# Half-precision routing in batches of eight columns, with the probabilities carried in the token rows

## The chip, the cores and the metric

The kernel runs on one core of a Trainium2 chip. The metric is the device time of one execution in microseconds. The kernel before has a median of 1599.21 us over three runs (1596.06 to 1600.52).

## What is computed

64 sequences of 128 tokens (N = 8192 tokens), each token a row of 256 numbers. First a windowed cross attention, then a mixture of experts in which each token goes to 2 of 8 experts, with at most 2560 tokens for one expert:

```python
x = x + tanh(g_xattn[0]) * xattn(layernorm(x), ctx_1024, ...)     # 16 heads, window of 16
x = x + tanh(g_ffn[0]) * ffn(layernorm(x), w_g, c_fc, c_proj)

# ffn, on xf = layernorm(x) as 8192 rows of 256:
logits = xf @ w_g.T                                     # 8192 x 8
top_logits, top_idx = top_k(logits, 2)
router_probs = softmax(top_logits)
pos = cumsum(one_hot of the choices, all first choices ahead of all second ones)
rank = pos - 1 at the chosen expert;  valid = rank < 2560
buf[top_idx, rank] += xf * valid                        # the rows of each expert, in order
h = square(relu(buf @ c_fc[expert]))                    # 256 -> 1024
expert_out = h @ c_proj[expert]                         # 1024 -> 256
out = sum over the two choices of expert_out[top_idx, rank] * router_probs * valid
```

## The kernel before

Three stages follow one another, each a block of programs for all five engines with a barrier at its end.

The attention stage runs over the 64 sequences. It writes three things to DRAM: the attention's result (`out`), the normalised rows for the experts (`xn_rows`, 256 floats a row, L306), and the expert weights split into f16 high and low parts (`w_split`, one piece a sequence). The router's logits stay in SBUF (`logits`, 128 partitions x 64 sequences x 8 experts).

The routing stage (`route_and_experts`, L952 to L1153) turns the logits into tables. Column t of the 128 token columns (KT = 2 choices x 64 sequences) holds 128 tokens, one a partition. VectorE picks the first and second expert (L1043 to L1058) and computes the probabilities (L1060 to L1063). TensorE counts, with a triangular matrix (L1126), with totals for each expert and column (L1129), and with the offsets of all earlier columns (L1133 to L1137). VectorE waits for the totals (L1066) and for the sums (L1070), and computes each choice's slot: `hi` is the block of 128 slots, one of ST = 142, `lo` the place in it. `passed` and `e_of` (L1084, L1088) give the expert of each of the NT = 71 tiles of 256 rows (`etab`).

Then comes a loop over the 128 columns, with a ring of NB = 8 buffers, that inverts the map from token to slot. For one column, VectorE makes two comparisons in f32, `at_row` (128 columns against `lo`) and `at_col` (142 columns against `hi`) (L1106, L1107). GpSimd multiplies `at_row` by the token number (L1004), ScalarE by the probability (L1022), and TensorE adds the two products with `at_col` to two PSUM tables (L1142, L1144). `hot_done` tells GpSimd and ScalarE that a column is there, `tok_done` and `prob_done` tell TensorE, `hot_used` gives a buffer back. Behind the loop VectorE copies the tables out: `idx_all`, the row number of each slot, and `p_all`, its probability (L1116 to L1119).

SyncE's queue loads expert 0's weights (2 MB) in the routing stage (L950, L999) and the other seven in the expert stage, each waiting for the one ahead (L1193 to L1196).

The expert stage goes over 71 tiles of 256 rows. VectorE stages the indices and the probabilities of tile t+2 (`stage`, L1353, L1354, behind a wait for the scatter of tile t-2); GpSimd gathers the rows by indirect DMA two tiles ahead (L1207); TensorE transposes them (L1280) and runs the two layers in four steps of 512 hidden columns (L1299, L1313), with the first matrix product of a tile waiting for its expert's weights (`w_in`, L1292); ScalarE and VectorE make relu, square and the f16 low parts (L1259 to L1263, L1364, L1367); ScalarE scales the result by the probability (`p_st`, L1249), and GpSimd scatters it with addition into `out` (L1217).

## Time and profile before

| | before |
|---|---|
| median of three runs, us | 1599.21 |
| the profiled execution, us | 1599.14 |
| its span, us | 1597.3 |
| TensorE busy, us (share) | 1403.9 (88%) |
| VectorE busy | 1095.7 (69%) |
| ScalarE busy | 926.4 (58%) |
| GpSimd busy | 761.7 (48%) |

PE is TensorE's matrix products, PEld its weight loads, DVE VectorE, ACT ScalarE, POOL GpSimd, SP SyncE. A span is the time from the first to the last instruction of the execution. The share of busy time is an average over three stages with different limits, so it is read by stage. In a row of the timeline, an instruction's start and duration come first, and behind it in brackets the idle time of its engine and what ended it.

### The profile page before, as it was taken

What the parts mean: (1) busy time and instruction counts of PE and PEld (TensorE: products, weight loads), DVE (VectorE), ACT (ScalarE), POOL (GpSimd) and SP (SyncE); (2) the same over time, 40 slices, a digit from 0 to 9 for tenths busy, and PEclk for the clock granted to TensorE, in tenths of its full rate; (3) what the DMA queues carried; (4) which work ended last, traced back from release to release, by engine and by line L of the source; (5) the groups of instructions that cost most, each with busy time, mean ns of one, the idle gap of its engine ahead of it and who ended that gap; (6) DMA issues with size and microseconds to landing.
All of it is one profiled execution on the core that took longest, in us unless ns stands there. A gap on an engine that the chain in (4) does not pass through costs nothing. (4 is left out here: it accounts for less than half of the span.)

```text
span 1597.3 us, 49206 instructions
## 1 busy us (share of the span) xinstructions
PE 1403.9 (88%) x16250; PEld 1185.2 (74%) x16251; DVE 1095.7 (69%) x2254; ACT 926.4 (58%) x1686; POOL 761.7 (48%) x878
## 2 busy tenths in 40 slices
PE   3888888888888788669799999999999999999996
PEld 1566666666666566559688898888888889888885
DVE  4788888888888888769555555555555555555553
ACT  2566666667676767427455555555555555555553
POOL 2444444444454545227545454544545445454454
PEclk9899999999999999859899999999999999999998
DMA  3344344443444434500383332323233232232322
GB/s 130 100 118 120 114 119 117 118 117 117 117 121 118 117 117 122 150 10 0 134 280 60 48 49 43 51 46 48 46 46 50 46 49 47 45 49 46 49 46 40
DMA packets 94581, 134.16 MB, mean 84 GB/s; under 512 B 11056, under 2 KB 72656, under 8 KB 93456
## 3 DMA queue, kind: packets, MB, share of 16 engines
q1 hardware_dynamic: 67024, 94.86, 19.9%
q0 software_dynamic: 27456, 37.77, 14.7%
q8 instruction: 86, 1.41, 0.4%
q14 instruction: 15, 0.12, 0.0%
HBM read 73.61 MB, written 52.69 MB: 79 GB/s over the span
## 5 line engine op out<-in xcount | busy, mean ns | idle before, releaser
L1299 PE MATMUL pe_h<-xe_T,we_sb 128*128 128x256 f16 x3408 | 420.2, 273 | 12.4 <-issue 10.1
L1313 PE MATMUL pe_y<-we_sb,h_hl 128*128 x3408 | 418.2, 273 | 1.4 <-DVE h_hl L1367 1.4
L1364 DVE TENSOR_TENSOR sq_sb<-r_sb 128x512 f32<-128x512 f32 x284 | 195.9, 690 | 317.9 <-ACT r_sb L1259 310.2
L1299 PEld LDWEIGHTS pe_h<-xe_T,we_sb 128*128 x3408 | 332.5, 98 | 57.2 <-issue 18.0
L1313 PEld LDWEIGHTS pe_y<-we_sb,h_hl 128*128 128x128 f16 x3408 | 332.7, 98 | 40.2 <-issue 1.7
L1207 POOL DMA_INDIRECT rows_in<-xn_rows,idx_st x146 | 147.9, 1013 | 369.7 <-PE pe_x L1280 315.2
L1217 POOL DMA_INDIRECT out_rows<-y_sb,idx_st x142 | 246.2, 1734 | 46.8 <-issue 43.1
L1259 ACT ACTIVATE r_sb<-pe_h 128x512 f32<-128x512 f32 x284 | 167.6, 590 | 162.4 <-PE pe_h L1299 161.3
L1367 DVE TENSOR_TENSOR h_hl<-sq_sb,h_hl 128x512 f16<-128x512 f32 x284 | 196.6, 692 | 23.0 <-ACT h_hl L1263 3.6
L1263 ACT ACTIVATE h_hl<-r_sb 128x512 f16<-128x512 f32 x284 | 179.0, 630 | 21.2 <-ACT r_sb L1259 3.4
L1249 ACT ACTIVATE y_sb<-pe_y,p_st 128x256 f32<-128x256 f32 x142 | 67.2, 473 | 176.3 <-PE pe_y L1313 165.8
L855 DVE TENSOR_TENSOR osb<-ps_p,rinv 32x256 f32<-32x256 f32 x256 | 107.3, 419 | 29.9 <-PE ps_p L656 26.3
L625 PE MATMUL ps_p<-cst,es 128*128 128x128 f32 x512 | 72.0, 286 | 54.1 <-DVE osb L855 39.1
L625 PEld LDWEIGHTS ps_p<-cst,es 128*128 128x128 f32 x512 | 57.3, 145 | 77.1 <-DVE osb L855 58.7
L375 POOL TENSOR_TENSOR wp_s<-wp_raw,wp_s 128x512 f16<-128x512 f32 x64 | 74.2, 1159 | 68.4 <-ACT wp_s L490 68.4
L832 DVE TENSOR_TENSOR pT<-ps_p,pT 128x512 f16<-128x512 f32 x128 | 81.8, 678 | 30.1 <-ACT pT L508 29.8
L480 ACT ACTIVATE xn<-x,shift,rstd 128x256 f32<-128x256 f32 x64 | 38.4, 600 | 88.7 <-POOL shift L400 88.5
L615 PEld LDWEIGHTS ps_s<-kT,qd 64*128 64x128 f16 x3072 | 80.1, 95 | 12.2 <-issue 12.2
L615 PE MATMUL ps_s<-kT,qd 64*128 64x48 f16 x3072 | 87.0, 183 | 0.0
L508 ACT ACTIVATE pT<-ps_p 128x512 f16<-128x512 f32 x128 | 69.6, 590 | 27.0 <-PE ps_p L625 26.7
L472 ACT ACTIVATE es<-es 128x768 f32<-128x768 f32 x64 | 53.6, 838 | 49.3 <-DVE es L826 49.3
L1004 POOL TENSOR_TENSOR tok_row<-at_row,tokv 128x128 f32<-128x128 f32 x128 | 54.5, 439 | 53.8 <-DVE at_col L1107 52.9
(151 smaller groups left out, 2250.5 us busy)
## 6 DMA issues: line engine op xcount, KB each, us to landing
wp_raw<-in_w SPq DMA_DIRECT2D x64, 256.0 KB, 4.2
w_split<-wp_s SPq DMA_DIRECT2D x64, 256.0 KB, 3.1
we_sb<-w_split SPq DMA_DIRECT2D x8, 2048.0 KB, 8.3
xg<-in_x SPq DMA_DIRECT2D x18, 512.0 KB, 5.9
cg<-in_ctxT SPq DMA_DIRECT2D x18, 512.0 KB, 6.7
out_rows<-x SPq DMA_DIRECT2D x64, 128.0 KB, 2.5
xn_rows<-xn SPq DMA_DIRECT2D x64, 128.0 KB, 1.7
vw<-vw SPq DMA_DIRECT2D x32, 192.0 KB, 2.7
```

What stands on the lines that cost most here:

```text
L615: i = pe.matmul(bank[:, par * 4 + c * 2 + j, 0:KW], qd[rows, g, a, c, blk].rearrange("p v s -> p (v s)"), kT[rows, g, w, c, b, qb * QB:qb ...
L625: i = pe.transpose(ps_p[:, n // 4, (n % 4) * P:(n % 4 + 1) * P], es[:, r % 2, 2 * n:2 * n + 2].rearrange("p a s -> p (a s)"), ident)
L832: dve.tensor_tensor(pT[:, 1, 4 * h:4 * h + 4], ps_p[:, h].rearrange("p (b n) -> p b n", n=P), pT[:, 0, 4 * h:4 * h + 4], ALU.subtract).the ...
L855: i = dve.tensor_tensor(osb[rows], o[rows, :, v * HD:(v + 1) * HD], rinv[rows].rearrange("p j x h -> p (j x h)").unsqueeze(2).to_broadcast ...
L1207: pool.indirect_dma_start(rows_in[:, b, s], None, xn_rows, bass.IndirectOffsetOnAxis(ap=idx_st[:, q, s:s + 1], axis=0)).then_inc(g_in[b], 16)
L1217: pool.indirect_dma_start(out, bass.IndirectOffsetOnAxis(ap=idx_st[:, q, s:s + 1], axis=0), y_sb[:, b, s], None, compute_op=ALU.add).then_ ...
L1259: act.activation(r_sb[:, c % 2], ps_h[:, c % 2], ACT.Relu, scale=1.0 / WS).then_inc(relu_done, 1)
L1263: act.activation(h_hl[:, c % HR, 0], r_sb[:, c % 2], ACT.Square).then_inc(h_hi, 1)
L1299: i = pe.matmul(ps_h[:, c % 2, half * MT:(half + 1) * MT], weights(v, w, ci * F + f * P, P), xT[:, b, a, ci], start=(ci == 0 and w == 0 an ...
L1313: i = pe.matmul(ps_y[:, b, s, 0:D], h_hl[:, c % HR, a, half * MT + s * P:half * MT + (s + 1) * P], weights(v, w, at, D), start=(c == 0 and ...
L1364: dve.tensor_tensor(sq_sb[:, c % 2], r_sb[:, c % 2], r_sb[:, c % 2], ALU.mult).then_inc(sq_done, 1)
L1367: dve.tensor_tensor(h_hl[:, c % HR, 1], sq_sb[:, c % 2], h_hl[:, c % HR, 0], ALU.subtract).then_inc(h_lo, 1)
```

## The change

The routing is the same, in other forms:

- The one-hot choices, the triangular matrix, the totals and the offsets are bf16 (ScalarE converts the constants at the stage's beginning).
- The loop goes over 16 batches of 8 columns with two buffers. VectorE makes two comparisons for a batch, of 8x142 and of 8x128 results, in f16, with both operands repeated by broadcast. GpSimd multiplies the 8x142 by a number for the column, ScalarE multiplies each 142 of them by a number for the token, and TensorE makes one product a column, with 284 columns.
- The probabilities aren't sent through the loop. Each row of `xn_rows` gets 16 more floats (DX = 272), of which the first two are the two probabilities of the token; SyncE's queue writes them in one DMA between the loads of experts 1 and 2. All eight weight loads are issued in the routing stage, and TensorE waits for all of them once, behind the first tile's transposes.
- In the expert stage VectorE multiplies the two probabilities of a gathered row by a choice (`pick`) and adds them (`scale_rows`); the staged copy of `p_all` goes.
- `passed`, `e_of` and `etab` stand behind the loop. The table gives a column and a token number for each slot, from which six operations make row number and choice.

```diff
-        xn_rows = nc.dram_tensor("xn_rows", [N + TRASH, D], F32, kind="Internal").ap()
+        xn_rows = nc.dram_tensor("xn_rows", [N + TRASH, DX], F32, kind="Internal").ap()
...
-                    sp.dma_start(xn_rows[bass.ds(row, S), :], xn2[:, b]).then_inc(xn2_out[b], 16)
+                    sp.dma_start(xn_rows[bass.ds(row, S), 0:D], xn2[:, b]).then_inc(xn2_out[b], 16)
...
-    p_all = sb("p_all", [P, ST + SPARE])
+    pick = sb("pick", [P, ST + SPARE, TOPK])
...
-        oh = sr("oh", [P, TOPK, B, E])
+        oh = sr("oh", [P, TOPK, B, E], BF16)
+        trib, oneb = sr("trib", [P, P], BF16), sr("oneb", [P, P], BF16)
...
-        prob = sr("prob", [P, TOPK, B])
-        tot = sr("tot", [P, E])
-        tot_rows = sr("tot_rows", [P, E, P])
+        prob = sr("prob", [P, B, DX - D])
+        tot = sr("tot", [P, E], BF16)
+        tot_rows = sr("tot_rows", [P, E, P], BF16)
...
-        at_row = sr("at_row", [P, NB, P])
-        tok_row, prob_row = sr("tok_row", [P, NB, P]), sr("prob_row", [P, NB, P])
-        at_col = sr("at_col", [P, NB, ST])
+        lo_h, hi_h, col_h = sr("lo_h", [P, KT], F16), sr("hi_h", [P, KT], F16), sr("col_h", [P, KT], F16)
+        at_row, at_one = sr("at_row", [P, 2, NB, P], F16), sr("at_one", [P, 2, NB, ST], F16)
+        at_col = sr("at_col", [P, 2, NB, 2, ST], F16)
...
+        def batches(eng, step):
+            for q in range(2):
+                step(q, q)
+            with eng.Fori(0, KT // NB // 2 - 1) as i:
+                for b in range(2):
+                    step(2 * i + 2 + b, b)
+        def spread(ap, q, wide):
+            return ap[:, bass.ds(q * NB, NB)].unsqueeze(2).to_broadcast([P, NB, wide])
...
         @block.sync
         def _(sp):
             load_expert(sp, 0)
+            load_expert(sp, 1)
+            sp.wait_ge(prob_done, 2)
+            sp.dma_start(xn_rows[0:N, D:DX].rearrange("(t p) c -> p t c", p=P), prob[:, :, :]).then_inc(prob_out, 16)
+            for e in range(2, E):
+                load_expert(sp, e)
+            sp.wait_ge(prob_out, 16)
         @block.gpsimd
         def _(pool):
-            def token_row(t, j):
-                pool.tensor_tensor(tok_row[:, j], at_row[:, j], tokv[:, bass.ds(t, 1)].to_broadcast([P, P]), ALU.mult).then_inc(tok_done, 1)
-            for j in range(NB):
-                pool.wait_ge(hot_done, j + 1)
-                token_row(j, j)
-            with pool.Fori(1, KT // NB) as q:
-                for j in range(NB):
-                    pool.wait_ge(hot_used, NB * q - NB + j + 1)
-                    pool.wait_ge(hot_done, NB * q + j + 1)
-                    token_row(NB * q + j, j)
+            pool.memset(prob[:, :, :], 0.0).then_inc(zero_done, 1)
+            pool.tensor_scalar(col_h[:, :], cst[:, C_I128:C_I128 + KT], -float(KT), None, ALU.add).then_inc(zero_done, 1)
+            pool.wait_ge(zero_done, 2)
+            def kt_col(q, b):
+                pool.wait_ge(hot_done, q + 1)
+                pool.tensor_tensor(at_col[:, b, :, 0], at_one[:, b], spread(col_h, q, ST), ALU.mult).then_inc(col_done, 1)
+            batches(pool, kt_col)
...
         @block.scalar
         def _(act):
+            act.activation(trib[:, :], cst[:, C_TRI:C_TRI + P], ACT.Copy)
+            act.activation(oneb[:, :], cst[:, C_ONE:C_ONE + P], ACT.Copy).then_inc(wide_done, 1)
+            act.activation(i128[:, :], cst[:, C_I128:C_I128 + P], ACT.Copy)
+            act.activation(ist[:, :], cst[:, C_I160:C_I160 + ST], ACT.Copy).then_inc(wide_done, 1)
             act.wait_ge(dlt_done, 1)
             act.activation(ex[:, :], dlt[:, :], ACT.Exp).then_inc(exp_done, 1)
-            def weight_row(t, j):
-                act.activation(prob_row[:, j], at_row[:, j], ACT.Copy, scale=pval[:, bass.ds(t, 1)]).then_inc(prob_done, 1)
-            for j in range(NB):
-                act.wait_ge(hot_done, j + 1)
-                weight_row(j, j)
-            with act.Fori(1, KT // NB) as q:
+            def token_cols(q, b):
+                act.wait_ge(hot_done, q + 1)
                 for j in range(NB):
-                    act.wait_ge(hot_used, NB * q - NB + j + 1)
-                    act.wait_ge(hot_done, NB * q + j + 1)
-                    weight_row(NB * q + j, j)
+                    act.activation(at_col[:, b, j, 1], at_one[:, b, j], ACT.Copy, scale=tokv[:, bass.ds(NB * q + j, 1)]).then_inc(tok_done, 1)
+            batches(act, token_cols)
...
+            dve.wait_ge(zero_done, 1)
+            dve.tensor_scalar(prob[:, :, 0], inv[:, :], gtanh[:, 1:2], 1.0 / WS, ALU.mult, ALU.mult).then_inc(prob_done, 1)
+            dve.wait_ge(prob_done, 1)
+            dve.tensor_tensor(prob[:, :, 1], prob[:, :, 0], ex[:, :], ALU.mult).then_inc(prob_done, 1)
...
-            dve.tensor_tensor(passed[:, :, :], cst[:, C_TILE:C_TILE + NT].unsqueeze(2).to_broadcast([P, NT, E]),
-                              last[:, :].unsqueeze(1).to_broadcast([P, NT, E]), ALU.is_ge)
...
-            dve.tensor_reduce(e_of[:, :], passed[:, :, :], AX, ALU.add)
...
-            def hot(t, j):
-                dve.tensor_scalar(at_row[:, j], cst[:, C_I128:C_I128 + P], lo_f[:, bass.ds(t, 1)], None, ALU.is_equal)
-                dve.tensor_scalar(at_col[:, j], cst[:, C_I160:C_I160 + ST], hi_f[:, bass.ds(t, 1)], None, ALU.is_equal).then_inc(hot_done, 1)
-            for j in range(NB):
-                hot(j, j)
-            with dve.Fori(1, KT // NB) as q:
-                for j in range(NB):
-                    dve.wait_ge(hot_used, NB * q - NB + j + 1)
-                    hot(NB * q + j, j)
+            then(dve.tensor_scalar(hi_h[:, :], hi_f[:, :], -1.0, None, ALU.add))
+            dve.wait_ge(wide_done, 2)
+            def hot(q, b):
+                if not isinstance(q, int):
+                    dve.wait_ge(hot_used, q - 1)
+                dve.tensor_tensor(at_one[:, b], ist[:, :].unsqueeze(1).to_broadcast([P, NB, ST]), spread(hi_h, q, ST), ALU.is_equal).then_inc(hot_done, 1)
+                dve.tensor_tensor(at_row[:, b], i128[:, :].unsqueeze(1).to_broadcast([P, NB, P]), spread(lo_h, q, P), ALU.is_equal).then_inc(row_done, 1)
+            batches(dve, hot)
+            then(dve.tensor_tensor(passed[:, :, :], cst[:, C_TILE:C_TILE + NT].unsqueeze(2).to_broadcast([P, NT, E]),
+                                   last[:, :].unsqueeze(1).to_broadcast([P, NT, E]), ALU.is_ge))
+            dve.memset(pick[:, ST:ST + SPARE, :], 0.0)
+            then(dve.tensor_reduce(e_of[:, :], passed[:, :, :], AX, ALU.add))
+            dve.tensor_copy(idx_all[:, ST:ST + SPARE], cst[:, C_PB + ST:C_PB + ST + SPARE])
+            dve.tensor_scalar(etab[:, :], e_of[:, :], float(E - 1), None, ALU.min)
             dve.wait_ge(table_ps, 1)
-            dve.tensor_copy(p_all[:, 0:ST], ps_tab[:, 1, 0:ST])
-            dve.memset(p_all[:, ST:ST + SPARE], 0.0)
-            dve.tensor_tensor(idx_all[:, 0:ST], ps_tab[:, 0, 0:ST], cst[:, C_PB:C_PB + ST], ALU.add)
-            dve.tensor_copy(idx_all[:, ST:ST + SPARE], cst[:, C_PB + ST:C_PB + ST + SPARE])
+            dve.tensor_scalar(late[:, :], ps_tab[:, 0:ST], -float(B), None, ALU.is_lt)
+            then(dve.scalar_tensor_tensor(out=spot[:, :], in0=ps_tab[:, 0:ST], scalar=float(S), in1=cst[:, C_PB:C_PB + ST], op0=ALU.mult, op1=ALU.add))
+            dve.tensor_copy(pick[:, 0:ST, 0], late[:, :])
+            then(dve.scalar_tensor_tensor(out=spot[:, :], in0=late[:, :], scalar=float(N), in1=spot[:, :], op0=ALU.mult, op1=ALU.add))
+            dve.tensor_scalar(pick[:, 0:ST, 1], late[:, :], -1.0, 1.0, ALU.mult, ALU.add)
+            dve.tensor_tensor(idx_all[:, 0:ST], spot[:, :], ps_tab[:, ST:2 * ST], ALU.add)
...
-                pe.matmul(ps_pre[:, k], cst[:, C_TRI:C_TRI + P], oh[:, k].rearrange("p t e -> p (t e)"), start=True, stop=False)
+                pe.matmul(ps_pre[:, k], trib[:, :], oh[:, k].rearrange("p t e -> p (t e)"), start=True, stop=False)
             for e in range(E):
-                i = pe.matmul(ps_tot[:, e:e + 1], oh[:, :, :, e].rearrange("p k t -> p (k t)"), cst[:, C_ONE:C_ONE + 1], start=True, stop=True)
+                i = pe.matmul(ps_tot[:, e:e + 1], oh[:, :, :, e].rearrange("p k t -> p (k t)"), oneb[:, 0:1], start=True, stop=True)
...
-            def place(n, j, first, last):
-                pe.wait_ge(tok_done, n)
-                pe.matmul(ps_tab[:, 0, 0:ST], tok_row[:, j], at_col[:, j], start=first, stop=last)
-                pe.wait_ge(prob_done, n)
-                return pe.matmul(ps_tab[:, 1, 0:ST], prob_row[:, j], at_col[:, j], start=first, stop=last)
-            for j in range(NB):
-                place(j + 1, j, j == 0, False).then_inc(hot_used, 1)
-            with pe.Fori(1, KT // NB - 1) as q:
+            def place(q, b):
+                pe.wait_ge(row_done, q + 1)
+                pe.wait_ge(col_done, q + 1)
                 for j in range(NB):
-                    place(NB * q + j + 1, j, False, False).then_inc(hot_used, 1)
-            for j in range(NB):
-                i = place(KT - NB + j + 1, j, False, j == NB - 1)
+                    pe.wait_ge(tok_done, NB * q + j + 1)
+                    i = pe.matmul(ps_tab[:, 0:2 * ST], at_row[:, b, j], at_col[:, b, j].rearrange("p a n -> p (a n)"),
+                                  start=isinstance(q, int) and q == 0 and j == 0, stop=isinstance(q, int) and q == KT // NB - 1 and j == NB - 1)
+                return i
...
-    rows_in = sb("rows_in", [P, 2, SUB, D])
+    rows_in = sb("rows_in", [P, 2, SUB, DX])
+    p_two = sb("p_two", [P, SUB, 2])
...
-        for e in range(1, E):
-            sp.wait_ge(w_in, 16 * e)
-            load_expert(sp, e)
...
-                pe.wait_ge(w_in, 16 * v + 16)
...
+        pe.wait_ge(w_in, 16 * E)
...
-            cols = bass.ds(t * SUB, SUB)
-            dve.tensor_copy(p_st[:, q], p_all[:, cols])
-            dve.tensor_copy(idx_st[:, q], idx_all[:, cols]).then_inc(staged, 1)
+            dve.tensor_copy(idx_st[:, q], idx_all[:, bass.ds(t * SUB, SUB)]).then_inc(staged, 1)
+        def scale_rows(t, b, q):
+            dve.tensor_tensor(p_two[:, :, :], rows_in[:, b, :, D:D + 2], pick[:, bass.ds(t * SUB, SUB)], ALU.mult).then_inc(p_mul, 1)
+            dve.wait_ge(p_mul, t + 1)
+            dve.tensor_reduce(p_st[:, q], p_two[:, :, :], AX, ALU.add).then_inc(p_done, 1)
...
+                    scale_rows(t + 1, 1 - b, (q + 1) % RING)
...
```

## Rows read from the trace of the kernel before

**Rows 1.** Busy us of each engine in two stages, then granted clock, DMA share, GB/s.

```profile
705.77:778.76 72.99, 71.93 (x512) 67.51 (x512) 71.58 (x257) 51.36 (x128) 54.50 (x128) 0.95 0.00 0
779.90:791.00 11.10, 1.12 (x4) 0.72 (x4) 1.07 (x5) 0.60 (x1) 4.10 (x4) 0.55 0.83 296
```

**Rows 2.** What TensorE waited for, 860 to 1560: us in total, times, longest.

```profile
PE pe_h L1299 <- issue: 10.1, 16, 0.7
```

**Rows 3.** Timeline of counting and offsets; last, the page's group of f16 weight loads.

```profile
683.07 0.23 DVE L1063 TENSOR_TENSOR prob<-prob,ex 128x64 f32<-128x64 f32 x1
683.30 3.75 PE L1129 MATMUL ps_tot<-cst,oh 128*128 128x1 f32 x16
687.16 0.17 DVE L1067 COPY tot<-ps_tot 128x8 f32<-128x8 f32 x1 [3.87 <-PE ps_tot L1129]
688.56 7.07 PE L1136 MATMUL ps_pre<-cst,tot_rows 128*128 128x64 f32 x32
...
L1299 PEld LDWEIGHTS pe_h<-xe_T,we_sb 128*128 x3408 | 332.5, 98 | 57.2 <-issue 18.0
```

**Rows 4.** Timeline: the two operations on the tiles' experts.

```profile
700.46 0.75 DVE L1084 TENSOR_TENSOR passed<-cst,last 128x568 f32<-128x568 f32 x1
...
702.70 0.75 DVE L1088 TENSOR_REDUCE e_of<-passed 128x71 f32<-128x568 f32 x1
```

**Rows 5.** Groups by line, VectorE: busy us, mean ns, idle before.

```profile
L1083 DVE TENSOR_TENSOR own_base<-oh,base 128x1024 f32<-128x1024 f32 x1 | 1.2, 1218 | 0.0
```

**Rows 6.** Groups by line, ScalarE in the loop.

```profile
L1022 ACT ACTIVATE prob_row<-at_row,pval 128x128 f32<-128x128 f32 x128 | 51.4, 402 | 44.6 <-DVE at_col L1107 39.7 <-issue 2.3 <-PE ps_tab L1144 1.5
```

**Rows 7.** Groups by line, GpSimd: products and sums with a repeated operand.

```profile
L1004 POOL TENSOR_TENSOR tok_row<-at_row,tokv 128x128 f32<-128x128 f32 x128 | 54.5, 439 | 53.8 <-DVE at_col L1107 52.9 <-PE ps_tab L1144 0.8
L345 POOL TENSOR_TENSOR xb<-xg,gbo 128x1024 f32<-128x1024 f32 x16 | 37.7, 2353 | 0.1
```

**Rows 8.** Timeline of VectorE and GpSimd, 13 to 17; then line L352, min/median/max ns.

```profile
13.07 1.75 DVE L771 SCALAR_TENSOR_TENSOR w_hl<-w_raw,w_hl 128x1536 f16<-128x1536 f32 x1
14.39 2.41 POOL L352 TENSOR_TENSOR xT_hl<-full,xT_hl 128x1024 f16<-128x1024 f32 x1 [6.24 <-ACT full L434]
14.74 2.21 DVE L773 COPY bv_rep<-bv_p 128x256 f32<-128x256 f32 x1
...
L352 POOL TENSOR_TENSOR xT_hl<-full,xT_hl x16: 2127/2134/2411, 14.4 to 606.3; 128x1024 f16<-128x1024 f32 x16
```

**Rows 9.** Timeline of the loop: VectorE ahead of and inside GpSimd's products.

```profile
756.28 0.28 DVE L1107 TENSOR_SCALAR at_col<-cst,hi_f 128x142 f32<-128x142 f32 x1
...
756.33 0.85 POOL L1004 TENSOR_TENSOR tok_row<-at_row,tokv 128x128 f32<-128x128 f32 x2 [0.26 <-DVE at_col L1107]
...
756.49 0.42 DVE L1106 TENSOR_SCALAR at_row<-cst,lo_f 128x128 f32<-128x128 f32 x1
```

**Rows 10.** Timeline: the table's first copy, and the first tile's transposes.

```profile
778.76 0.30 DVE L1116 COPY p_all<-ps_tab 128x142 f32<-128x142 f32 x1 [1.41 <-PE ps_tab L1144]
...
788.17 1.12 PE L1280 MATMUL pe_x<-cst,rows_in 128*128 128x128 f32 x4 [9.45 <-DMA rows_in<-xn_rows,idx_st]
```

**Rows 11.** DMA queues (packets, MB, share of 16 engines): 673 to 700, 9 to 10, whole.

```profile
q1 hardware_dynamic: 144, 2.10, 21.0%
...
q1 hardware_dynamic: 671, 0.12, 64.8%
...
q0 software_dynamic: 27456, 37.77, 14.7%
```

**Rows 12.** Timeline: output copies of three tiles, and VectorE's wait between.

```profile
828.45 1.07 ACT L1249 ACTIVATE y_sb<-pe_y,p_st 128x256 f32<-128x256 f32 x2 [2.36 <-PE pe_y L1313]
...
832.44 0.17 DVE L1353 COPY p_st<-p_all 128x2 f32 x1 [5.55 <-DMA out_rows<-y_sb,idx_st]
...
841.91 1.07 ACT L1249 ACTIVATE y_sb<-pe_y,p_st 128x256 f32<-128x256 f32 x2 [2.53 <-PE pe_y L1313]
...
852.83 1.07 ACT L1249 ACTIVATE y_sb<-pe_y,p_st 128x256 f32<-128x256 f32 x2 [2.36 <-PE pe_y L1313]
```

More of the change, by code:

```diff
@@ L48 @@
 SPARE = 2 * SUB
+DX = D + 16
 CE = DC * F + FC * D
@@ L267, in _ @@
             sp.wait_ge(init_pool, 1)
-            for rows in (xn_rows, out):
+            for rows, wide in ((xn_rows, DX), (out, D)):
                 sp.dma_start(rows[N:N + TRASH, :].rearrange("(t p) d -> p t d", p=P),
-                             zrow[:, :].unsqueeze(1).to_broadcast([P, SUB, D])).then_inc(zero_out, 16)
+                             zrow[:, 0:wide].unsqueeze(1).to_broadcast([P, SUB, wide])).then_inc(zero_out, 16)
             for n in range(2):
@@ L971, in route_and_experts @@
         passed, e_of = sr("passed", [P, NT, E]), sr("e_of", [P, NT])
-        own_base, tbase = sr("own_base", [P, KT, E]), sr("tbase", [P, KT])
+        own_base, tbase = sr("own_base", [P, KT, E], BF16), sr("tbase", [P, KT])
         slot_f = sr("slot_f", [P, KT])
@@ L1061, in _ @@
             then(dve.reciprocal(inv[:, :], den[:, :]))
-            then(dve.tensor_scalar(prob[:, 0], inv[:, :], gtanh[:, 1:2], 1.0 / WS, ALU.mult, ALU.mult))
-            then(dve.tensor_tensor(prob[:, 1], prob[:, 0], ex[:, :], ALU.mult))
+            dve.wait_ge(zero_done, 1)
+            dve.tensor_scalar(prob[:, :, 0], inv[:, :], gtanh[:, 1:2], 1.0 / WS, ALU.mult, ALU.mult).then_inc(prob_done, 1)
+            dve.wait_ge(prob_done, 1)
+            dve.tensor_tensor(prob[:, :, 1], prob[:, :, 0], ex[:, :], ALU.mult).then_inc(prob_done, 1)
             dve.wait_ge(tot_ps, 1)
@@ L1094, in _ @@
             then(dve.tensor_copy(hi_f[:, :], hi_i[:, :]))
-            dve.tensor_copy(lo_f[:, :], lo_i[:, :])
+            dve.tensor_copy(lo_h[:, :], lo_i[:, :])
             dve.tensor_copy(tr_f[:, :], tr_i[:, :])
             then(dve.scalar_tensor_tensor(out=hi_f[:, :], in0=hi_f[:, :], scalar=1.0, in1=valid_t[:, :], op0=ALU.add, op1=ALU.mult))
-            dve.tensor_scalar(hi_f[:, :], hi_f[:, :], -1.0, None, ALU.add)
             dve.tensor_tensor(tokv[:, :], cst[:, C_TOK:C_TOK + KT], tr_f[:, :], ALU.subtract)
-            then(dve.tensor_tensor(pval[:, :], prob[:, :, :].rearrange("p k t -> p (k t)"), valid_t[:, :], ALU.mult))
@@ L1136, in _ @@
                     i = pe.matmul(ps_pre[:, k].rearrange("p (t e) -> p t e", e=E)[:, :, e], tot_rows[:, e],
-                                  cst[:, C_TRI + k * B:C_TRI + (k + 1) * B], start=False, stop=(e == E - 1))
+                                  trib[:, k * B:(k + 1) * B], start=False, stop=(e == E - 1))
             i.then_inc(sums_ps, 1)
-            def place(n, j, first, last):
-                pe.wait_ge(tok_done, n)
-                pe.matmul(ps_tab[:, 0, 0:ST], tok_row[:, j], at_col[:, j], start=first, stop=last)
-                pe.wait_ge(prob_done, n)
-                return pe.matmul(ps_tab[:, 1, 0:ST], prob_row[:, j], at_col[:, j], start=first, stop=last)
-            for j in range(NB):
-                place(j + 1, j, j == 0, False).then_inc(hot_used, 1)
-            with pe.Fori(1, KT // NB - 1) as q:
-                for j in range(NB):
-                    place(NB * q + j + 1, j, False, False).then_inc(hot_used, 1)
-            for j in range(NB):
-                i = place(KT - NB + j + 1, j, False, j == NB - 1)
+            def place(q, b):
+                pe.wait_ge(row_done, q + 1)
+                pe.wait_ge(col_done, q + 1)
+                for j in range(NB):
+                    pe.wait_ge(tok_done, NB * q + j + 1)
+                    i = pe.matmul(ps_tab[:, 0:2 * ST], at_row[:, b, j], at_col[:, b, j].rearrange("p a n -> p (a n)"),
+                                  start=isinstance(q, int) and q == 0 and j == 0, stop=isinstance(q, int) and q == KT // NB - 1 and j == NB - 1)
+                return i
+            nb = KT // NB
+            for q in range(2):
+                place(q, q).then_inc(hot_used, 1)
+            with pe.Fori(0, nb // 2 - 2) as n:
+                for b in range(2):
+                    place(2 * n + 2 + b, b).then_inc(hot_used, 1)
+            for b in range(2):
+                i = place(nb - 2 + b, b)
             i.then_inc(table_ps, 1)
```

23 lines of the change are left out of this document (15 added, 8 removed).

## The prediction

> **What bounds the kernel now.** I read the stage table first (busy time of each engine in windows of time). In the routing stage the loop over the 128 token columns takes 72.99 us, with VectorE busy for 71.58 of them, and between its end and the first expert tile lie 11 us in which TensorE has 1.12 us of work [rows 1]. Then the waits of TensorE: in 700 us of the expert stage it waits 10.1 us in all, only on its own issue [rows 2]. So the expert stage is bound by TensorE, and no saving on another engine there moves the end. Ahead of it, every us of the routing stage delays the whole expert stage; it is a serial prefix. Last the timeline of the routing stage, for who waits for whom.
>
> The profiled execution took 1599.14 us, 1.84 more than its span of 1597.3; the median shown is 1599.21, so the sum made on the span needs no other correction.
>
> **The parts ahead of the loop.** The triangular, count and offset products change from f32 to half precision. In the trace each f32 product is two records: the eight count products are 16 records in 3.75 us, the sixteen offset products 32 records in 7.07 us, 0.22 us a record [rows 3]. With the product of the totals ahead of them (two more records) that is 7.5 us. Half precision needs one record for each product. At the same 0.22 us a record the 17 products cost 3.7 us; at the 98 ns that an f16 weight load takes in the expert stage [rows 3] they cost 1.7. I take 2.1, near the f16 row, since the form is the same and only the clock may be lower: 5.4 us gone (3.8 to 5.8). The count products then end at about 683.1, before VectorE has finished its probabilities (683.07 + 0.23), so the copy of the totals moves from 687.16 to 683.4: 3.75 us gone, after which VectorE's own chain is late. In VectorE's chain behind it, the comparison `passed` and its reduction, 0.75 us each with 0.1 of it under the next operation, move behind the loop: 1.3 us [rows 4]. The other operations keep one f32 or PSUM operand and stay. Conversions on ScalarE and the clearing of `prob` on GpSimd start at the block's beginning, beside VectorE's selection of the two experts; I charge 0.2 us for GpSimd getting in VectorE's way. Sum: the loop starts 10.3 us earlier, at about 695.5.
>
> **The loop.** 128 columns become 16 batches of 8. Each batch costs
> - VectorE: two comparisons, 8x142 = 1136 and 8x128 = 1024 results. The nearest row is `own_base`, also two SBUF inputs, one repeated, 1024 results: 1.22 us [rows 5]. Against `passed`, 568 results in 0.75, the slope is 1.03 ns a result, so 1.05 of the 1.22 are elements and 0.17 is fixed. Half precision could halve the slope; the nearest row is of this form at full price, and I take it: 1.17 + 0.17 between the two + 1.05 = 2.39 us. Low end 1.3.
> - ScalarE: eight scaled copies. One of 128 columns took 402 ns [rows 6]; 142 columns 0.41; so 3.3 and a wait, 3.5 us.
> - GpSimd: one multiplication of 1136 elements with a repeated operand. 1024 elements took 2.35 us with an operand repeated over four rows [rows 7], and 2.13 for a plain subtraction with f16 out [rows 8]; for 1136 that is 2.6 and 2.4 us; I take 2.6, the one with a repeated operand. Low end 1.9, high end, at the 439 ns for 128 of the multiplication that it replaces [rows 7], 3.9 us.
> - TensorE: eight products of 284 columns, at most 0.24 us each at the lower clock: 1.9 us.
>
> If these ran side by side, ScalarE would pace the loop at 3.5 us. They don't, as three rows near the start show: a two-input VectorE operation runs 13.07 to 14.82 unhindered; a GpSimd subtraction begun at 14.39 takes 2.41 us, against a median of 2.13, and ends 1.98 after VectorE's end; a VectorE copy of only 256 elements begun at 14.74 takes 2.21 us and ends 0.15 after GpSimd [rows 8]. They wait for each other's whole instruction. The loop of before has the same pattern: a VectorE comparison takes 0.28 us when it begins ahead of GpSimd's pair of products and 0.42 when it begins inside, ending 0.16 behind the first of the two (756.33 + half of 0.85) [rows 9].
>
> The Trainium skill, "SBUF — State Buffer", section "SBUF: two separate sides", says the same of VectorE operations with two SBUF inputs: one port pair, held exclusively for the whole instruction. The trace agrees: 2.41 against 2.13. "Vector Engine (DVE) Microarchitecture Reference", section 5.1, also of the Trainium skill, adds that a two-source 16-bit operation in which one input repeats one element ran at the single rate; no row here shows that.
>
> So a batch costs VectorE's 2.39 plus GpSimd's 2.6 less the 0.15 that its start hides, plus 0.03 of handing over: 4.87 us. Sixteen are 77.9, and the last batch's eight products (1.9) follow: 79.8 us against 72.99, **6.8 us lost**. Bounds of the period: 4.2 (GpSimd at 1.9) to 5.1; outside them lie rivals. ScalarE's 3.5 and TensorE's 1.9 fit inside, so the removed row products are no gain here.
>
> **Behind the loop.** `passed`, its reduction and `etab` (about 1.7 us, the first held until GpSimd's last multiplication ends) lie beside the last products. The table needs six operations of 142 columns with two waits instead of four: from the 0.30 us of such a copy [rows 10], some 1.5 us instead of 0.64: 0.9 lost.
>
> **The weights.** All eight loads now run in the routing stage, and TensorE waits for all before the first tile. The one load that runs here today took 21.0% of a window of 27 us on 16 engines, 5.7 us [rows 11]; eight back to back are 45 us, from about 674. Between the second and the third stands the probability write, 8192 pieces of 64 bytes, 512 for each of the 16 DMA engines. Small pieces in the first microseconds cost 0.648 x 16 / 671 = 15 ns each; packets of the indirect transfers, mean 1.4 KB, cost 0.147 x 1597 x 16 / 27456 = 137 ns [rows 11]. So 8 to 70 us; I take 20, nearer the small pieces. All weights are in at 674 + 45 + 20 = 739, at the worst row 789; the first tile needs them at 791.0 less what is gained, about 787. The edit costs nothing with 48 us of cover, and without it its excess beyond (787 - 719)/512 = 133 ns a piece.
>
> What it gives back: the first gathers no longer share the DMA engines with four loads. TensorE waited 9.45 us for them, to 788.17 [rows 10]; nothing here shows them alone, and I take 1.5 us (0 to 2.5). And in the fourth tile VectorE stood 5.55 us for a scatter that landed late among the last loads, and the distance between two output copies grew to 841.91 - 828.45 = 13.46 against 10.92 for the next: 2.5 us gone [rows 12].
>
> **In the expert stage** two VectorE operations a tile (about 0.4 us) replace a copy of 0.16; VectorE has half of each tile free and TensorE waits for none of it [rows 2], so nothing. GpSimd's new wait before a gather is for a step a tile old. Rows of 1088 bytes add 6% to gathers that are a tile ahead: nothing. Without that cover a tile would pay the 0.25 us, 17 us in all.
>
> **Sum on the span:** 1597.3 - 10.3 + 6.8 + 0.9 - 1.5 - 2.5 = 1590.7; with 1.84 around it **1592.5 us**.
>
> **Rivals.**
> 1. *VectorE and GpSimd overlap after all, or the comparisons run at double rate.* Then ScalarE paces: 1.3 + 16 x 3.5 + 1 = 58.3 instead of 79.8: 1571 us. For it: one row alone shows a two-input operation against GpSimd, the others have one input. Against: that row [rows 8]. Chance 0.17.
> 2. *GpSimd is cheaper on half precision* (1.3 to 1.9 us; no row has f16 on both inputs): periods of 3.6 to 4.2, time 1576 to 1582. Chance 0.12.
> 3. *Slower than before: GpSimd's multiplication goes by the price of the one it replaces*, 3.9 us a batch, as eight short rows rather than one long one. With the lock the period is 6.2 and the loop 101 us: 1614. For it: the four-row operand cost 0.22 us more than the plain subtraction [rows 7, 8]. Against: its excess is small. It turns the sign from a period of 5.5 us, GpSimd at 3.2. Chance 0.07.
> 4. *The probability write is late*: at 200 ns a piece the weights land at 821, 34 us after they are wanted: 1626. The highest row is 137, of packets twenty times larger. Chance 0.04.
> 5. *The change does not take the products' time*: half-precision records at the f32 price, 1594 us, inside the forecast's own range.
>
> The forecast has 0.60, its own range 1586 to 1599. A measurement of this kernel can tell about 0.3%, 4.8 us, from no change: faster is below 1594.4. Two thirds of the forecast's chance lie below that (0.40), with rivals 1 and 2 that makes 0.69; same is 0.20 of the forecast and 0.01 of the third, 0.21; slower is the rest of rivals 3 and 4, 0.10. The range from 1570 to 1602 leaves out half of rival 1's spread, and rivals 3 and 4.
>
> **What would show it.** In the loop's window: a period near 4.9 us, VectorE's comparisons of 1.2 to 1.3 us alone and about 3.5 when they start beside GpSimd, no two of them inside a GpSimd multiplication; ScalarE idle for a quarter. Rival 1 shows ScalarE without idle time. The totals' copy near 683.4, the loop's start near 695.5; the last weight landing before the loop's end; no 13 us tile. The prediction is wrong if the loop's time lies outside 68 to 84 us, or if TensorE's first product waits for the weights.

## The result, and the profile after

The changed kernel takes 1577.93 us in the median of 4 runs (1577.63 to 1578.58), beside 1599.72 of the kernel before on the same chip: a ratio of 0.9869, interval 0.9852 to 0.9886. A second series gave 0.9881 (0.9851 to 0.9910). So the change wins 21.8 us; 6.7 were forecast. The profiled execution took 1578.58 us, its span is 1576.8: 20.5 us less than the span before. Cut at the same five places, the span went as follows:

| part of the span | before | after | gain | forecast |
|---|---|---|---|---|
| up to the first VectorE operation of routing (code unchanged) | 673.25 | 673.75 | -0.5 | 0 |
| from there to the loop | 32.52 | 22.17 | 10.35 | 10.3 |
| loop over the token columns | 72.99 | 70.66 | 2.3 | **-6.8** |
| table to the first staged indices | 1.22 | 1.79 | -0.6 | -0.9 |
| staged indices to the first transposes | 8.19 | 5.60 | 2.6 | 1.5 |
| first transposes to the end | 809.13 | 802.83 | 6.3 | 2.5 |

First, the stage table of the changed kernel, the same columns as [rows 1], for the loop:

```profile
695.92:766.58 70.66, 33.07 (x128) 17.23 (x128) 68.29 (x37) 40.60 (x128) 46.32 (x16) 0.50 0.36 154
```

VectorE is busy for 68.29 of the loop's 70.66 us, with 32 comparisons that take some 41 us when nothing holds them. The timeline of one batch (start, duration) shows what the rest is:

```profile
748.43 1.21 DVE L1124 TENSOR_TENSOR at_row<-i,lo_h 128x1024 f16<-128x1024 f16 x1
748.65 2.54 ACT L1047 ACTIVATE at_col<-at_one,tokv 128x142 f16<-128x142 f16 x8 [1.75 <-DVE at_one L1123]
748.69 2.89 POOL L1031 TENSOR_TENSOR at_col<-at_one,col_h 128x1136 f16<-128x1136 f16 x1 [1.38 <-DVE at_one L1123]
749.78 3.00 DVE L1123 TENSOR_TENSOR at_one<-ist,hi_h 128x1136 f16<-128x1136 f16 x1
752.70 1.21 DVE L1124 TENSOR_TENSOR at_row<-i,lo_h 128x1024 f16<-128x1024 f16 x1
...
762.38 2.62 DVE L1128 TENSOR_TENSOR passed<-cst,last 128x568 f32<-128x568 f32 x1
```

GpSimd's product begins inside VectorE's row comparison and runs on for 1.94 us after that has ended (749.64 to 751.58); the column comparison, begun at 749.78, ends 1.20 us behind it (752.78). The period is 752.70 - 748.43 = 4.27 us: 1.21 of the one comparison, 1.94 of GpSimd, 1.20 of the other, less the 0.08 by which the next one begins before it ends. ScalarE's eight columns, 0.317 us apart, are done ahead of GpSimd. The last row is `passed`, behind the loop's last comparison: it has two f32 inputs in SBUF, meets GpSimd's last product, and takes 2.62 us instead of 0.75 [rows 4].

Ahead of the loop, the rows that answer to [rows 3]:

```profile
673.75 0.94 DVE L1062 TENSOR_SCALAR io<-cst 128x8 f32<-128x8 f32 x1 [0.53 <-PEq L930]
683.11 0.62 PE L1153 MATMUL ps_tot<-oneb,oh 128*128 128x1 bf16 x8
684.54 0.15 DVE L1086 CAST tot<-ps_tot 128x8 bf16<-128x8 f32 x1
685.53 1.87 PE L1160 MATMUL ps_pre<-trib,tot_rows 128*128 128x64 bf16 x16
687.44 0.24 DVE L1091 TENSOR_TENSOR over<-ps_cnt,cst 128x80 f32<-128x80 f32 x1 [2.01 <-PE ps_pre L1160]
695.92 1.34 DVE L1123 TENSOR_TENSOR at_one<-ist,hi_h 128x1136 f16<-128x1136 f16 x1
```

The count products take 0.62 us instead of 3.75, the offset products 1.87 instead of 7.07, and the totals' copy waits for nothing. Behind the loop: the table, the first gather's wait (7.42; 9.45 in [rows 10]), two output copies for [rows 12], TensorE's waits over the 700 us that answer to [rows 2], and from the DMA view of 673 to 760 us the issues (KB each, median us to landing).

```profile
766.58 0.31 DVE L1137 TENSOR_SCALAR late<-ps_tab 128x142 f32<-128x142 f32 x1 [0.50 <-PE ps_tab L1169]
768.37 0.24 DVE L1381 COPY idx_st<-idx_all 128x2 int32<-128x2 int32 x2 [0.30 <-PEq L953]
773.97 1.11 PE L1309 MATMUL pe_x<-cst,rows_in 128*128 128x128 f32 x4 [7.42 <-DMA rows_in<-xn_rows,idx_st]
...
813.72 1.05 ACT L1278 ACTIVATE y_sb<-pe_y,p_st 128x256 f32<-128x256 f32 x2 [2.41 <-PE pe_y L1341]
...
824.63 1.05 ACT L1278 ACTIVATE y_sb<-pe_y,p_st 128x256 f32<-128x256 f32 x2 [2.38 <-PE pe_y L1341]
...
PE pe_h L1327 <- issue: 7.9, 16, 0.6
...
we_sb<-w_split SPq DMA_DIRECT2D x8, 2048.0 KB, 14.6
xn_rows<-prob SPq DMA_DIRECT2D x1, 512.0 KB, 8.2
```

The 13 us tile is gone (10.91 between the third and the fourth copy, 13.46 before), and TensorE's issue waits fell from 10.1 to 7.9. The share of the DMA engines that is busy is 0.92 from 715 to 722 us and 0.02 from 722 to 724: the weights are in long before they are wanted. The probability write landed 8.2 us after its issue.

### The profile page after: what moved, and what is told of

The parts are those of the page before. It is cut to its first block, busy times and chain, and to the rows that moved or that the text cites. A ratio compares the mean times of both kernels' runs of the same rounds, so it can differ in the third digit from the quotient of the medians.

```text
span 1576.8 us, 47256 instructions
## 1 busy us (share of the span) xinstructions
PE 1353.0 (86%) x15838; PEld 1127.4 (71%) x15840; DVE 1099.2 (70%) x2104; ACT 916.7 (58%) x1690; POOL 757.8 (48%) x768
## 3 DMA queue, kind: packets, MB, share of 16 engines
q8 instruction: 85, 1.39, 0.3%
## 4 chain that ended last, share of the span: by engine, by line
PE 50%; issue 1%; DMA 0%; POOL 0%; ACT 0%; DVE 0%; POOLq 0%
PE pe_h L1327 24%; PE pe_y L1341 24%; PE pe_x L1309 2%; DMA rows_in<-xn_rows,idx_st 0%; POOL out_rows L1245 0%; DVE xe_T L1391 0%; ACT xe_T L1267 0%; ACT y_sb L1278 0%; POOL rows_in L1235 0%; DVE idx_st L1381 0%; POOLq L1244 0%
## 5 line engine op out<-in xcount | busy, mean ns | idle before, releaser
L673 PE MATMUL ps_m<-wo_sb,oT 128*128 128x256 f32 x256 | 73.7, 411 | 0.8 <-ACT oT L513 0.8
```

## The experiments

Each is one edit of the changed kernel, with one further edit on top in the later ones. Ratios are to the kernel before on the same chip. Because the unchanged attention stage ends up to 3.4 us apart from run to run, small differences are read from the length of their own stage.

**1. The numbers that VectorE compares against, in PSUM.** The two rows of numbers become slices of a PSUM bank, in f32; ScalarE writes them as before.

```diff
-        i128, ist = sr("i128", [P, P], F16), sr("ist", [P, ST], F16)
+        ps_iota = rt.enter_context(nc.psum_tensor("ps_iota", [P, 512], F32))
+        i128, ist = ps_iota[:, 0:P], ps_iota[:, P:P + ST]
```

> The changed kernel's loop repeats every 4.27 us: 1.14 from the start of a row comparison to the end before GpSimd's product, 1.94 of GpSimd alone, 1.20 of the column comparison alone. Theory (lock): VectorE's two comparisons, each with two SBUF inputs, and GpSimd's product exclude each other. With the two rows of numbers that they compare against in PSUM each comparison has one SBUF input, so nothing excludes: VectorE then needs about 2.6 us a batch, GpSimd about 2.1, ScalarE 2.54 and a wait, period 2.6 to 2.8, loop 43 to 48 us instead of 70.66, time near 1553. Rival (buffers): two buffers and the way back over TensorE pace the loop; moving the numbers changes nothing, period 4.2 to 4.4, time 1578.

Measured: 1559.67 us, ratio 0.9767 (0.9749 to 0.9785). The loop's window and its groups (count, busy us, mean ns of one, idle before):

```profile
696.24:746.87 50.63, 32.01 (x128) 16.86 (x128) 41.81 (x37) 40.05 (x128) 33.30 (x16) 0.53 0.51 218
...
L1032 POOL TENSOR_TENSOR at_col<-at_one,col_h 128x1136 f16<-128x1136 f16 x16 | 33.3, 2081 | 35.9 <-DVE at_one L1124 35.9
L1124 DVE TENSOR_TENSOR at_one<-ps_iota,hi_h 128x1136 f16<-128x1136 f32 x16 | 21.4, 1338 | 8.3 <-PE ps_tab L1170 8.2
```

The exclusion is shown: the column comparisons take 1.34 us in the mean and not 3, and GpSimd's product takes 2.08 instead of 2.89, though both engines do what they did. The Trainium skill, "SBUF — State Buffer", section "SBUF: two separate sides", counts VectorE operations with two SBUF inputs among those that exclude GpSimd; this run agrees, 1.34 against 3.00 us for the same comparison with one of its inputs moved. The edit also turns the numbers into f32; that the type alone would end the exclusion is unlikely, since `passed`, with f32 inputs in SBUF, was held in the changed kernel (2.62 us), but no run keeps the numbers as f32 in SBUF. The loop fell by 20.0 us and not by 23 to 28: a new wait took the place of the old one, 8.2 us of VectorE waiting until TensorE has released a buffer.

**2. Four buffers instead of two**, alone (the loops step by four and wait for the batch four back):

```diff
-        at_row, at_one = sr("at_row", [P, 2, NB, P], F16), sr("at_one", [P, 2, NB, ST], F16)
-        at_col = sr("at_col", [P, 2, NB, 2, ST], F16)
+        at_row, at_one = sr("at_row", [P, 4, NB, P], F16), sr("at_one", [P, 4, NB, ST], F16)
+        at_col = sr("at_col", [P, 4, NB, 2, ST], F16)
...
-                    dve.wait_ge(hot_used, q - 1)
+                    dve.wait_ge(hot_used, q - 3)
```

> Four buffers for the comparisons and columns instead of two, so VectorE waits for a batch four back. Lock: the period stays 4.2 to 4.3 and the time 1578 within 2 us. Buffers: the wait for the batch two back (one row shows VectorE released by TensorE after 0.24 us) goes, period falls to VectorE's 2.6 to 3.5, loop 45 to 58 us, time 1553 to 1566.

Measured: 1582.24 us, ratio 0.9908 (0.9891 to 0.9925), with an attention stage that ended 2.5 us later than in the changed kernel's profile; the loop is as long to the hundredth:

```profile
698.46:769.12 70.66, 32.99 (x128) 17.10 (x128) 70.08 (x37) 40.60 (x128) 46.60 (x16) 0.50 0.37 155
```

Buffers don't pace the changed kernel. VectorE's busy time grew from 68.29 to 70.08, the 1.8 us that it used to wait for a buffer: it now stands longer inside its comparisons, held by GpSimd.

**3. VectorE makes the column-number product itself.**

```diff
-                pool.tensor_tensor(at_col[:, b, :, 0], at_one[:, b], spread(col_h, q, ST), ALU.mult).then_inc(col_done, 1)
...
+                dve.wait_ge(hot_done, q + 1)
+                dve.tensor_tensor(at_col[:, b, :, 0], at_one[:, b], spread(col_h, q, ST), ALU.mult).then_inc(col_done, 1)
```

> VectorE multiplies the column numbers itself, behind its two comparisons; GpSimd has no part in the loop. Lock: three VectorE operations at the 1.2 to 1.34 us that they take alone, period 3.5 to 3.8, loop 58 to 63 us, time 1566 to 1571: faster than sharing, although VectorE has half as much again to do. Buffers or hand-over: VectorE has more to do in the same chain, period 4.3 or more, time 1578 or more.

Measured: 1570.52 us, ratio 0.9834 (0.9815 to 0.9853).

```profile
697.02:757.53 60.51, 33.06 (x128) 17.25 (x128) 59.98 (x53) 40.60 (x128) 0.00 (x0) 0.50 0.43 182
...
L1120 DVE TENSOR_TENSOR at_col<-at_one,col_h 128x1136 f16<-128x1136 f16 x16 | 21.3, 1333 | 0.0
L1117 DVE TENSOR_TENSOR at_one<-ist,hi_h 128x1136 f16<-128x1136 f16 x16 | 21.3, 1332 | 0.0
```

The work that the change gave to GpSimd is done by VectorE in 1.33 us a batch, and the loop is 10.15 us shorter than with the two sharing it. The column comparison on f16 in SBUF (1.332) costs what it costs from f32 in PSUM (1.338): half precision gave the comparisons no speed.

**4. GpSimd's product on f32 inputs.**

```diff
-        lo_h, hi_h, col_h = sr("lo_h", [P, KT], F16), sr("hi_h", [P, KT], F16), sr("col_h", [P, KT], F16)
-        at_row, at_one = sr("at_row", [P, 2, NB, P], F16), sr("at_one", [P, 2, NB, ST], F16)
+        lo_h, hi_h, col_h = sr("lo_h", [P, KT], F16), sr("hi_h", [P, KT], F16), sr("col_h", [P, KT])
+        at_row, at_one = sr("at_row", [P, 2, NB, P], F16), sr("at_one", [P, 2, NB, ST])
```

> GpSimd's product reads f32 instead of half precision (the comparison's result and the column numbers in f32; its output stays in half precision). Forecast had 2.6 us for this product, the loop shows about 2.1. Theory (operands): half precision on both inputs is what made it cheaper; with f32 GpSimd's stretch alone grows by 0.3 to 0.5, period 4.6 to 4.8, loop 76 to 79, time 1583 to 1586. Rival (form): the repeated operand of this form is simply cheaper than the row that the forecast took, whatever the type: period 4.3, time 1578.

Measured: 1578.83 us, ratio 0.9887 (0.9871 to 0.9904); the loop takes 70.71 us and GpSimd's sixteen products 46.40, 2.90 each beside VectorE, as with half precision. So the type was not what made it cheaper than forecast; the next run on this is 9.

```profile
695.60:766.31 70.71, 33.07 (x128) 17.25 (x128) 68.33 (x37) 40.60 (x128) 46.40 (x16) 0.50 0.37 156
```

**5. Seven of the loads back in the expert stage**, with TensorE's wait in every tile and without the one wait for all:

```diff
-            load_expert(sp, 1)
...
-            for e in range(2, E):
-                load_expert(sp, e)
...
+        for e in range(1, E):
+            sp.wait_ge(w_in, 16 * e)
+            load_expert(sp, e)
...
+                pe.wait_ge(w_in, 16 * v + 16)
...
-        pe.wait_ge(w_in, 16 * E)
```

> The changed kernel with seven of the eight weight loads back in the expert stage, one behind another as before the change, and TensorE's wait for its expert's weights back in every tile. Between the routing stage and the end the change won 8.9 us: 2.6 until the first tile's transposes and 6.3 behind them, where the forecast had 1.5 and 2.5. Theory (loads): all of it is the loads' doing (gathers that share the DMA engines, the 13 us tile, the wait in every tile): +8 to +9 us, time 1586 to 1587, the 13 us tile back and the first transposes 8 us behind the table. Rival: about half comes from elsewhere (the probabilities fetched with the rows, VectorE's shorter stage): +4 to +5, time 1582 to 1583.

**6. Loads early, only the wait in every tile back:**

```diff
                 pe.wait_ge(xe_lo, t + 1)
+                pe.wait_ge(w_in, 16 * v + 16)
```

> All loads early as in the changed kernel, but TensorE's wait for the weights of its expert is back in every tile; it never has to stop there. TensorE's idle time on its own issue over the expert stage was 10.1 us before (16 of 0.6 in the 700 us shown) and 7.9 after. Theory: the wait itself, against a number worked out in a register, costs about 0.14 us in each tile, so this kernel is 2 to 3 us slower than the changed one, near 1580.5. Rival: a wait that is already fulfilled costs nothing, and the issue time fell for another reason: same time within 0.8 us.

Measured: 1589.01 us, ratio 0.9936 (0.9920 to 0.9952), for the fifth; 1582.41 us, ratio 0.9904 (0.9889 to 0.9920), for the sixth, on one chip. The rows of the fifth (staging, first transposes, two copies 12.54 us apart with a tile's transposes between them), then of the sixth the same two copies and the issue waits:

```profile
771.24 0.24 DVE L1381 COPY idx_st<-idx_all 128x2 int32<-128x2 int32 x2 [0.30 <-PEq L953]
779.96 1.11 PE L1309 MATMUL pe_x<-cst,rows_in 128*128 128x128 f32 x4 [10.55 <-DMA rows_in<-xn_rows,idx_st]
...
821.29 1.05 ACT L1278 ACTIVATE y_sb<-pe_y,p_st 128x256 f32<-128x256 f32 x2 [2.38 <-PE pe_y L1342]
...
832.39 0.66 PE L1309 MATMUL pe_x<-cst,rows_in 128*128 128x128 f32 x4 [1.39 <-DMA rows_in<-xn_rows,idx_st]
...
833.83 1.05 ACT L1278 ACTIVATE y_sb<-pe_y,p_st 128x256 f32<-128x256 f32 x2 [3.99 <-PE pe_y L1342]
```

```profile
815.25 1.05 ACT L1278 ACTIVATE y_sb<-pe_y,p_st 128x256 f32<-128x256 f32 x2 [2.38 <-PE pe_y L1342]
...
826.17 1.05 ACT L1278 ACTIVATE y_sb<-pe_y,p_st 128x256 f32<-128x256 f32 x2 [2.38 <-PE pe_y L1342]
...
PE pe_h L1328 <- issue: 9.8, 16, 0.7
```

With the loads late the first gathers take 8.72 us from the staged indices to the transposes instead of 5.60, all of the 2.6 us won and 0.5 more. For the products, I take the time from the first one's start to the last group's end, less the first group of 24, whose length hangs on when the granted clock rises (4.15 to 5.30 us in these runs). The first and the last group of products, in the changed kernel, the sixth, the fifth, and the kernel before:

```profile
776.69 4.24 PE L1327 MATMUL pe_h<-xe_T,we_sb 128*128 128x256 f16 x24 [1.61 <-DVE xe_T L1391]
...
1560.10 4.09 PE L1341 MATMUL pe_y<-we_sb,h_hl 128*128 x36
```

```profile
778.16 4.15 PE L1328 MATMUL pe_h<-xe_T,we_sb 128*128 128x256 f16 x24 [1.71 <-DVE xe_T L1392]
...
1563.53 4.09 PE L1342 MATMUL pe_y<-we_sb,h_hl 128*128 x36
```

```profile
782.78 5.30 PE L1328 MATMUL pe_h<-xe_T,we_sb 128*128 128x256 f16 x24 [1.71 <-DVE xe_T L1391]
...
1571.25 4.09 PE L1342 MATMUL pe_y<-we_sb,h_hl 128*128 x36
```

```profile
791.03 4.57 PE L1299 MATMUL pe_h<-xe_T,we_sb 128*128 128x256 f16 x24 [1.75 <-DVE xe_T L1358]
...
1579.75 4.09 PE L1313 MATMUL pe_y<-we_sb,h_hl 128*128 x36
```

That is 783.26, 785.31, 787.26 and 788.24 us. The wait alone costs 2.05 us (the other kernels of this page that leave it out take 783.3 to 783.6), and it appears as issue time, 9.8 against 7.9. It isn't spread over the tiles. In these 700 us there are 16 issue waits, one for each turn of TensorE's loop, which holds four tiles, and each is 0.12 us longer. Inside a turn the output copies stay 10.92 us apart in both kernels; every fourth distance grows from 11.58 to 11.70 in the mean. What takes the time at the turn isn't shown.

The late loads cost another 1.95, of which 1.62 lies in the long tile (12.54 against 10.92), where TensorE waits 1.39 us for gathered rows. Together that is 4.0 of the 5.0 us won here. The last 1.0 lies nearly all in the same tile, which took 13.46 us in the kernel before: the loads alone don't bring it back to that length, and what else made it longer isn't shown.

So the loads and their wait account for 3.1 + 4.0 of the 8.9 us: less than the theory's all, more than the rival's half. (From the first VectorE operation of routing to the end the fifth run is 8.2 us longer than the changed kernel, within the 8 to 9 expected, but 1.1 of that is the first group of 24.) In the sixth run the size that the theory gave (2 to 3 us) holds, but the price is paid once a turn and not in each tile.

**7. Numbers in PSUM and four buffers**, edits 1 and 2 together.

> With the numbers in PSUM the exclusion is gone, and the loop took 50.6 us, 3.05 a batch: VectorE now stands 0.5 to 1.3 us before a column comparison until TensorE has released a buffer. This kernel has four buffers as well. Theory: with the exclusion gone the way back over TensorE is what paces, so four buffers, worth nothing alone (loop 70.66 as with two), are now worth 5 to 7 us: period 2.55 (VectorE's two comparisons, ScalarE's eight columns), loop 44 to 46 us, time 5 to 7 below the version with two buffers. Rival: ScalarE's eight columns with their hand-over pace at about 3 a batch anyway: same 50 us.

Measured: **1550.36 us**, ratio 0.9697 (0.9664 to 0.9731); the changed kernel, run again beside it, took 1579.39. The loop, and one period of its timeline:

```profile
696.20:737.09 40.89, 21.84 (x128) 13.00 (x128) 40.80 (x37) 38.96 (x128) 33.28 (x16) 0.86 0.64 271
...
717.62 8.59 ACT L1048 ACTIVATE at_col<-at_one,tokv 128x142 f16<-128x142 f16 x28
720.00 1.33 DVE L1124 TENSOR_TENSOR at_one<-ps_iota,hi_h 128x1136 f16<-128x1136 f32 x1
721.25 1.22 DVE L1125 TENSOR_TENSOR at_row<-ps_iota,lo_h 128x1024 f16<-128x1024 f32 x1
721.51 2.08 POOL L1032 TENSOR_TENSOR at_col<-at_one,col_h 128x1136 f16<-128x1136 f16 x1 [0.30 <-DVE at_one L1124]
722.38 1.34 DVE L1124 TENSOR_TENSOR at_one<-ps_iota,hi_h 128x1136 f16<-128x1136 f32 x1
```

Buffers, worth nothing alone, are worth 9.7 us once the exclusion is gone; the period is VectorE's own 2.38 (720.00 to 722.38), with ScalarE (8.59 / 28 = 0.307 a column) and GpSimd running beside it. ScalarE has hardly any room left: eight columns are 2.46 us, so it falls 0.08 us behind in each batch, which the buffers hide. The gain is more than the 5 to 7 expected: the expectation added the two comparisons up without their overlap.

**8. ScalarE clears the probabilities' rows**, on top of 7; GpSimd's conversion of the column numbers waits for the probabilities.

```diff
-            pool.memset(prob[:, :, :], 0.0).then_inc(zero_done, 1)
+            pool.wait_ge(prob_done, 2)
...
+            act.activation(prob[:, :, :].rearrange("p t c -> p (t c)"), cst[:, 0:B * (DX - D)], ACT.Copy, scale=0.0).then_inc(zero_done, 1)
```

> Numbers in PSUM, four buffers, and in addition ScalarE clears the probabilities' rows instead of GpSimd, whose conversion of the column numbers moves to a place where VectorE waits. The routing stage's first VectorE operation took 0.94 us beside GpSimd's clearing (0.17 before the change). Theory: GpSimd's clearing held it; it goes back to 0.17 and the loop starts 0.7 to 0.8 us earlier after it. Rival: the operation is slow for another reason (its block's start): 0.94 stays. In the time this is 0.05%, not to be told from none; the row decides.

Measured: 1550.64 us, ratio 0.9703 (0.9670 to 0.9735): no difference from 7 that can be told.

```profile
673.85 0.17 DVE L1064 TENSOR_SCALAR io<-cst 128x8 f32<-128x8 f32 x1 [0.53 <-PEq L930]
...
695.40 1.34 DVE L1125 TENSOR_TENSOR at_one<-ps_iota,hi_h 128x1136 f16<-128x1136 f32 x1
...
734.79 2.05 PE L1171 MATMUL ps_tab<-at_col,at_row 128*128 128x284 f16 x8 [1.12 <-POOL at_col L1032]
...
736.88 0.31 DVE L1139 TENSOR_SCALAR late<-ps_tab 128x142 f32<-128x142 f32 x1 [0.50 <-PE ps_tab L1171]
```

The same last products in run 7:

```profile
735.59 1.30 PE L1170 MATMUL ps_tab<-at_col,at_row 128*128 128x284 f16 x8 [1.13 <-POOL at_col L1032]
```

The operation is back at 0.17, so GpSimd's clearing had held it; the loop starts 21.55 us into the routing stage instead of 22.18 in run 7. But its length is 41.48 instead of 40.89 us, and nearly all of the gain is gone at the table. VectorE's sixteen batches take 38.07 us in both; the difference is at the end. Here the granted clock stood at 0.50 in the last eight products, which took 2.05 us, and the table waited 0.50 us for them; in run 7 it stood at 1.00, they took 1.30, and nothing waited.

**9. Forms of GpSimd's product**, on top of 1, three of each behind the loop.

> Numbers in PSUM, two buffers; behind the loop, while VectorE waits, GpSimd runs 8 forms of the product three times each on 1136 elements: half precision with each number repeated along a column (the loop's form), half precision plain, f32 with numbers repeated along a column, f32 plain, f32 with a row repeated, f32 and half precision mixed to half precision plain, half precision to f32, f32 to half precision with numbers repeated. The time of the whole is longer by these and isn't compared. Loop: 2.08 us. Forecast 2.6 came from a row with a row operand repeated, f32 (2353 for 1024). Theory 1 (form): a number that is repeated along a column is read cheaper than a plain second operand: 2.08 for the repeated forms whatever the type, 2.3 to 2.6 for plain and for the repeated row. Theory 2 (lock in the old row): all forms take about 2.1 when VectorE is quiet, and the old row was long because VectorE held it up. Theory 3 (type): f32 forms 2.5, half precision 2.1.

Measured: 1614.87 us, with the added operations in it, so it isn't compared. The table by line, GpSimd (minimum, median, maximum ns, then the first and last start in us):

```profile
L1050 POOL TENSOR_TENSOR o<-at_one,col_h x6: 2079/2080/2154, 746.9 to 794.0; 128x1136 f16<-128x1136 f16 x3, 128x1136 f32<-128x1136 f16 x3
L1050 POOL TENSOR_TENSOR o<-s32a,col x6: 2082/2082/2082, 760.6 to 800.5; 128x1136 f32<-128x1136 f32 x3, 128x1136 f16<-128x1136 f32 x3
L1050 POOL TENSOR_TENSOR o<-s32a,s32b x6: 2382/2479/2575, 767.1 to 780.0; 128x1136 f32<-128x1136 f32 x6
L1050 POOL TENSOR_TENSOR o<-at_one x3: 2326/2326/2327, 753.4 to 758.2; 128x1136 f16<-128x1136 f16 x3
```

The first two rows are numbers repeated along a column: 2.08 us, in all four mixes of types. The third holds the plain f32 form, run first (2.575), and the one with an f32 row repeated (2.38); plain half precision takes 2.33. The form decides, as in theory 1; the type plays a part only in the plain form. All of these are products: the row that the forecast took is a sum (L345), and no run here has that.

## Why the prediction came out wrong

The sign, the whole range (1570 to 1602) and the mechanism held; the size did not: 1592.5 us forecast, with 1586 to 1599 as the forecast's own range, and 1577.93 measured. On the spans the difference is 13.9 us, and 9.1 of it is one step.

- **The step that failed is the loop's, in its GpSimd term**: "for 1136 that is 2.6 and 2.4 us; I take 2.6, the one with a repeated operand". It measured 2.08 alone. "Repeated operand" put two forms together: the row that I took repeats a row of many numbers, and the product in the loop repeats one number along 142 places. Run 9 has both as f32 products, 2.38 and 2.08: the form is 0.30 of the 0.52 us. The other 0.22 lies between the row that I took, a sum that comes to 2.6 at 1136, and the product of the same form; its cause stays open. Sixteen times 0.52 is 8.3 us; most of the rest is VectorE's share, 1.21 + 1.20 - 0.08 = 2.33 instead of 2.39. This turned the loop from a loss of 6.8 into a gain of 2.3. The bounds (a period of 4.2 to 5.1) held it, at their low end; rival 2 gave it as cheapness of half precision, which run 4 refutes. That rival's times, 1576 to 1582, hold the measured one by luck: its price of 1.3 to 1.9 us did not come true, and gains in other stages made up for it.
- **The exclusion was right**: the period is the sum of the two engines' times, and runs 1 and 3 take it away from either side. Rival 1 fell, in both of its halves.
- **Ahead of the loop**, 10.35 against 10.3, with errors that cancel: the counts, the offset products and VectorE's chain gained a little more than forecast (3.9, 5.6 and 1.6 against 3.75, 5.4 and 1.3), and GpSimd's clearing cost 0.77 where I charged 0.2; run 8 shows it.
- **ScalarE's columns**, 0.317 us apart, not 0.41: eight in a row overlap. It decides nothing here; in run 7 a price of 0.41, 3.3 us for eight, would have set the period. TensorE's eight products took 2.05 us at the lower clock where I had at most 1.9; they stand in the sum once, so this is 0.15 us.
- **Behind the loop**: the table cost 0.6 (0.9 forecast). The first gathers gained 2.6; the bound was 2.5 and the value taken 1.5.
- **The expert stage** gained 6.3 where I had 2.5. The forecast had the long tile but left TensorE's wait in every tile out: it was in the diff, and I took the issue waits of [rows 2] for a fixed cost. Run 6 puts 2.05 us on it. The long tile gave the 2.5 us forecast (13.46 to 10.91), though run 5 brings only 1.6 of them back, so the loads were not all of its cause. The tail behind the last product (0.85 us shorter) stays unexplained.
- **Weights and probabilities**: nothing waited for them, and the write landed in 8.2 us: 512 pieces for each DMA engine, at most 16 ns each, the low end of 8 to 70. Rival 4 fell. Rival 3 fell by the GpSimd price, rival 5 by 1.87 us for 16 products.
